# Four spreading products on all 128 rows of TensorE, and a new order of the steps on every engine

### What is the reference?

```
def layer(x, attn, ffn):
    xn = layernorm(x)
    return x + attn(xn) * silu(ffn(xn))

# layer 0: causal attention with rotary positions; ffn: one of 8 experts by argmax
scores = einsum('bsh,eh->bse', xn, gate_w); onehot = one_hot(argmax(scores), 8)
ffn0 = xn + einsum('bsef,bse->bsf', einsum('bsh,efh->bsef', xn, expert_w), onehot)

# layer 1: full attention with biases and slopes; ffn: two of 8 experts, each 128 -> 256 -> 128
topw, topi = top_k(softmax(xn @ Wg), 2); topw /= sum(topw)
h = relu(einsum('nd,edf->enf', xn, W1)); y = einsum('enf,efd->end', h, W2)
ffn1 = einsum('ne,end->nd', combine, y)     # combine: the two weights, zero elsewhere
```

### What was edited?

The row table `ohT` of layer 1 gets 128 partitions instead of 8; VectorE clears it once at the start, ScalarE waits for that and writes its first 8 partitions as before. The "near" products contract over all 128 rows (with the whole column of the identity) instead of over 8, and the scheduler treats them as of the all-rows form. All values of `RANK` are replaced, which gives another order of steps on every engine and another assignment of PSUM banks. No step is added or left out but the memset.

```
--- before.py
+++ after.py
@@ -132,14 +132,15 @@
 SLACK = {PE: 0.0, ACT_E: 0.0, DVE: 0.0, POOL: 0.083, SP: 0.0}
 STICK = 0.3
 RANK = {
-    "k": (-109.69, -26.84), "mT": (-32.19, -80.42), "layer": 100.0, "chain": (-96.46, -211.97),
-    "lo": (-54.83, 33.68), "sel": (117.61, -28.49), "mx": (-79.3, 25.68), "st": (-47.04, -59.01),
-    "pv": (-13.46, -145.95), "oc": (-140.18, -32.75), "oT": (-312.64, 67.37), "v": (94.89, 34.61),
-    "gate": (22.79, -93.41), "gate2": (43.33, 175.57), "gate2_each": (1.71, 73.24), "bc": (0.02, 39.31),
-    "xe": (3.59, 0.61), "xe_each": (0.68, 67.09), "y0": (-62.34, 3.82), "h": (-0.81, 34.45), "y1": (-2.12, 22.21),
-    "hid": 170.98, "slopes": -19.0, "gating": (-143.79, 78.96), "tail": (81.34, 258.52), "reader": (-55.48, 81.62),
-    "piece": -20.54, "kz": (32.15, 151.66), "fixed": -142.67, "half": 188.41, "path": 60.31, "near": 7.72,
-    "near_each": -3.09, "later": -47.06, "zero": 76.38, "ones": (-217.71, 163.54),
+    "k": (-161.87, -1206.69), "mT": (-212.62, -963.46), "layer": -764.29, "chain": (-310.75, -1181.69),
+    "lo": (1818.67, -2668.9), "sel": (1286.75, 1138.45), "mx": (-528.3, 110.76), "st": (1302.36, -294.7),
+    "pv": (-357.81, 695.19), "oc": (-223.61, 1882.26), "oT": (1234.89, -418.34), "v": (1869.11, -158.55),
+    "gate": (460.7, -1111.26), "gate2": (2061.45, 383.29), "gate2_each": (-599.84, 282.48), "bc": (4.45, -749.49),
+    "xe": (747.9, -490.48), "xe_each": (-283.75, -381.0), "y0": (-303.04, 1107.7), "h": (-284.05, 158.25),
+    "y1": (427.95, -116.54), "hid": 1367.85, "slopes": 1295.35, "gating": (479.22, -702.54),
+    "tail": (1230.0, 1331.86), "reader": (-368.17, -591.01), "piece": 376.44, "kz": (-1055.77, -1048.2),
+    "fixed": -401.89, "half": 837.57, "path": 539.72, "near": -1345.97, "near_each": -105.47, "later": -128.94,
+    "zero": 261.04, "ones": (-1082.33, -1559.43),
 }
 
 
@@ -353,12 +354,12 @@
 
 def row_group(step):
 
-    return step[3] if step[0] == "sel" else 0 if step[0] == "near" else None
+    return step[3] if step[0] == "sel" else None
 
 
 def form_of(step):
 
-    return 1 if step[0] in ("sel", "near") else 2 if step[0] == "pv" else 0
+    return 1 if step[0] == "sel" else 2 if step[0] == "pv" else 0
 
 
 def list_schedule():
@@ -603,7 +604,7 @@
               ("logit", "shift", "eq", "val", "oh1", "oh2", "exp", "rest", "shift2", "both", "share")}
         lgs = {n: sb(f"gs_{n}", [P, NBLK]) for n in ("max", "vmax", "max2", "vmax2", "csum", "rcsum")}
         weight = [sb(f"weight{l}", [P, NBLK, E]) for l in LAYERS]
-        ohT = [sb(f"ohT{l}", [E, SEQ]) for l in LAYERS]
+        ohT = [sb("ohT0", [E, SEQ]), sb("ohT1", [P, SEQ])]
         spread = [sb(f"spread{e}", [P, SEQ]) for e in range(E)]
         hid = [sb(f"hid{i}", [P, HCOLS]) for i in range(HID)]
         y_sum, y_sig = ([packed["rope"][:, 0:SEQ], sb("y_prod", [P, SEQ])], [packed["rope"][:, SEQ:2 * SEQ], xnT[0][:]])
@@ -709,7 +710,7 @@
                     c = cols_of(t)
                     if step == steps_of(SP, ("bc", l, t))[0]:
                         sp.wait_ge(*W.emptied(("ohT", l, t)))
-                        sp.dma_start(rows_dram[l][:, c], ohT[l][:, c]).then_inc(rows_stored[l, t], 16)
+                        sp.dma_start(rows_dram[l][:, c], ohT[l][0:E, c]).then_inc(rows_stored[l, t], 16)
                         sp.wait_ge(rows_stored[l, t], 16)
                     if l == 1:
                         sp.wait_ge(*y0_step.at(("y0", 0, t, e)))
@@ -873,7 +874,7 @@
                     t, e = step[2:]
                     pe.wait_ge(*W.emptied(("ohT", l, t)))
                     W.take(pe, step)
-                    pe.matmul(bank[:, 0:HCOLS], ident[0:E, e:e + 1].to_broadcast([E, P]), ohT[l][:, cols_of(t)], start=True, stop=True)\
+                    pe.matmul(bank[:, 0:HCOLS], ident[:, e:e + 1].to_broadcast([P, P]), ohT[l][:, cols_of(t)], start=True, stop=True)\
                       .then_inc(full, 1)
                 elif kind == "h":
                     t, e, f = step[2:]
@@ -966,7 +967,9 @@
                 elif kind == "ohT":
                     c = cols_of(step[2])
                     act.wait_ge(*W.filled(step))
-                    nc.scalar.copy(ohT[l][:, c], W.bank(step)[0:E, c]).then_inc(W.free_sem(step), 1)
+                    if l == 1:
+                        act.wait_ge(zeroed, 2)
+                    nc.scalar.copy(ohT[l][0:E, c], W.bank(step)[0:E, c]).then_inc(W.free_sem(step), 1)
                 elif kind == "gate2":
                     t = step[2]
                     b = blocks_of(t)
@@ -1027,6 +1030,7 @@
             dve.memset(warm_in[:], 0.0).then_inc(warm_set, 1)
             dve.memset(neg_half[:], -0.5).then_inc(halves, 1)
             dve.memset(max_part[:].bitcast(F32), 0.0).then_inc(zeroed, 1)
+            dve.memset(ohT[1][:], 0.0).then_inc(zeroed, 1)
 
             def gate_op(l, t, n):
 
```

### What does the profiler show before the change?

One profiled execution on the slowest core, in us unless ns is written; L12 is line 12 of the kernel. 1 busy time (PEld: TensorE's weight loads), 2 busy tenths in 40 slices (PEclk: granted clock), 3 DMA queues, 4 the chain that ended last, 5 costly groups with the idle time before them and its releaser, 6 DMA issues.

```text
span 168.9 us, 4096 instructions; the slowest of 8 cores (164.2 to 168.9 us)
## 1 busy us (share of the span) xinstructions
PE 158.0 (94%) x1250; PEld 123.9 (73%) x1250; DVE 119.5 (71%) x368; ACT 103.7 (61%) x240; POOL 47.7 (28%) x93
## 2 busy tenths in 40 slices
PE   7649989999999999999998999999999999999991
PEld 3238767879698967857875886889879878786850
DVE  6655959998899898375558895898929884961132
ACT  5820599645293728976367257888359916676940
POOL 5650000478996311220160014700000000400003
PEclk9956999999999999999999999999999999999999
DMA  5871024433990000003420261000000000000001
GB/s 122 234 269 20 0 50 98 139 77 106 251 411 25 0 4 0 4 0 70 104 51 19 55 201 53 0 0 4 0 4 2 0 4 0 0 4 0 0 0 62
DMA packets 7387, 10.31 MB, mean 61 GB/s; under 512 B 900, under 2 KB 6404, under 8 KB 7112
## 3 DMA queue, kind: packets, MB, share of 16 engines
q1 hardware_dynamic: 7216, 9.93, 20.9%
q10 hardware_dynamic: 152, 0.14, 0.3%
HBM read 8.36 MB, written 0.29 MB: 51 GB/s over the span
## 4 chain that ended last, share of the span: by engine, by line
PE 80%; DVE 9%; ACT 3%; DMA 2%; issue 2%; POOL 1%; POOLq 0%; ACTq 0%; DVEq 0%
PE bank L810 15%; PE bank L794 15%; PE bank L828 15%; PE bank L884 8%; PE bank L893 8%; PE bank L870 4%; PE bank L749 4%; DVE bank L1180 3%; DMA x_in<-in_x 2%; PE bank L837 2%; DVE xn L1106 2%; PE bank L758 2%; PE bank L802 2%; ACT k_heads L953 1%; PE bank L876 1%
## 5 line engine op out<-in xcount | busy, mean ns | idle before, releaser
L983 ACT ACTIVATE probs<-bank 128x512 f32<-128x512 f32 (+1 forms) x112 | 55.3, 573 | 8.8 <-PE bank L810 6.9
L794 PE MATMUL bank<-k_heads,q_rows 128*128 128x512 f32 (+3 forms) x128 | 51.8, 435 | 1.1 <-ACT k_heads L953 1.0
L1183 DVE TENSOR_REDUCE row_max<-bank 128x1 f32<-128x512 f32 x64 | 42.2, 688 | 12.1 <-PE bank L794 11.2
L810 PE MATMUL bank<-q_maxed,k_heads 128*128 128x256 f32 x224 | 41.5, 290 | 0.2
L810 PEld LDWEIGHTS bank<-q_maxed,k_heads 128*128 128x128 f32 x224 | 36.4, 189 | 5.2 <-issue 1.2
L1180 DVE CUSTOM_DVE_ANT_0 bank<-bank,in_second_s 128x256 f32<-128x256 f32 (+1 forms) x64 | 30.2, 514 | 3.9 <-PE bank L794 3.3
L794 PEld LDWEIGHTS bank<-k_heads,q_rows 128*128 128x128 f32 x128 | 22.8, 189 | 5.1 <-issue 3.2
L828 PE MATMUL bank<-probs,v_ext 128*32 128x256 f32 (+1 forms) x448 | 25.5, 367 | 0.0
L1267 POOL CAST max_part<-row_max 128x8 fp32r<-128x8 f32 x16 | 3.2, 198 | 76.3 <-DVE row_max L1183 49.8
L1010 ACT ACTIVATE hid<-bank 128x256 f32<-128x256 f32 x32 | 12.3, 395 | 14.9 <-PE bank L884 14.4
L1283 POOL TENSOR_TENSOR spread<-xnT,spread 128x256 f32<-128x256 f32 x28 | 19.8, 737 | 3.8 <-DMA spread<-expert_rows 3.8
(11 more groups left out here) (124 smaller groups left out, 190.0 us busy)
## 6 DMA issues: line engine op xcount, KB each, us to landing
spread<-expert_rows SPq DMA_DIRECT2D x28, 128.0 KB, 3.6
in_w_s<-in_w SPq DMA_DIRECT2D x2, 1024.0 KB, 8.8
k_heads<-k_rows SPq DMA_DIRECT2D x8, 96.0 KB
in_second_s<-in_second SPq DMA_DIRECT2D x1, 645.5 KB, 8.5
in_rope_s<-in_rope SPq DMA_DIRECT2D x1, 512.0 KB, 5.9
in_expert_s<-in_expert SPq DMA_DIRECT2D x1, 512.0 KB, 9.3
k_heads<-k_rows SPq DMA_DIRECT2D x4, 72.0 KB
in_rows_s<-in_rows SPq DMA_DIRECT2D x1, 258.5 KB, 6.6
```

Of the source, the lines that this page charges most:

```text
L794: mm = pe.matmul(bank[:, c:c + n], q_rows[:, g, P * qb:P * qb + P], k_heads[:, g, m, 0:n], start=True, stop=True)
L810: mm = pe.matmul(bank[:, c:c + queries(t, q0)], k_heads[:, g, m, P * kb:P * kb + P], q_maxed[:, g, q0:HCOLS * (t + 1)], start=True, stop=True)
L983: nc.scalar.activation(probs_of(l, g, t)[:, i, m, 0:n], W.bank(step)[:, 0:n], ACT.Exp, scale=1.0 / SQRT_DK)\
L1183: ins = dve.tensor_reduce(most, scores, AX.X, ALU.max)
```

### How fast was the old version?

| | us |
|---|---|
| time, median of 3 runs (lowest to highest) | 170.66 (170.43 to 171.91) |
| span of the profiled execution, slowest core | 168.9 |
| spans of all cores | 164.2 to 168.9 |
| TensorE busy | 158.0 (94%) |
| VectorE busy | 119.5 (71%) |
| ScalarE busy | 103.7 (61%) |
| GpSimd busy | 47.7 (28%) |

### What happened to the run time?

Slower: a run takes 0.54% more time than it did.

Measured beside each other in 20 runs each, the kernel before took a median of 171.70 us and the changed one 172.12 us. The ratio is 1.0054 (95% interval 1.0027 to 1.0080): slower by half a per cent, where 169.9 us against 170.66 us had been forecast, a gain of 0.4%. Medians here are of all runs; ratios, and means over runs, are of fast runs alone, without those in which one die ran longer at a lower clock or the time was over 1.5% above the fastest.

What follows compares the result with a forecast made beforehand. The prediction took TensorE to bound the kernel. About 0.8 us less in its dense middle and nothing at either end gave 170.66 - 0.8 = 169.9 us, range 167.0 to 172.8.

Steps and rivals of the forecast that it cites:

- the dense middle: TensorE's stretch from 16 to 155 us, idle for 1.6 us; the new order was to save about 0.8 us there.
- a new wait behind GpSimd or VectorE: At the start, TensorE's work put behind something else: costs 3 us, giving 173.5 us; slower by over 1% had chance 0.25.
- the new shape is worth 0.2 us either way: Four spreading products over 128 rows: same streaming time, fewer form changes but no overlap with 32-row products; 0.2 us either way.
- the memset of 0.44 us is absorbed by the wait for the second half of the input: At the start, the added 0.44 us memset fits in VectorE's 1.41 us idle wait for input, so costs nothing.

### Why was the prediction wrong?

**The main cause is one order on GpSimd.** The new ranks make GpSimd multiply the spread rows of layer 0's second half as 4, 6, 7, 5, 3, 2, 1, 0, while they are loaded as 0 to 7. The next row maxima, which TensorE needs, stand behind the multiplication of row 7, whose load lands last (at 51.32 us on the slowest core). TensorE then idled 1.17 us of the 45 to 56 us on average, where it had idled 0.07, and 1.90 us before one product on the slowest core. With these eight multiplications put in load order, and nothing else changed, the idle time fell to 0.18 us and the kernel took 0.9883 times the time of before, against 1.0026 for the changed kernel on the same chip (1.0054 in the first measurement). The same edit in a changed kernel that has the old 8-row products and no memset took it from 1.0041 to 0.9940. Moving just the multiplication of row 7 ahead of those maxima in the kernel before made that kernel slower, 1.0071 times.

**The step that failed: TensorE bounds the dense middle, a new order shrinks or grows its gaps there, and this brings 0.8 us.** The sum took half of the 1.6 idle us of TensorE off and had no term for a new wait there. The gaps did shrink: outside the 45 to 56 us, TensorE's idle time from 17 to 155 us fell from 1.69 to 0.57 us on the mean core, by 1.12 us. But the new wait for GpSimd took 1.10 us, and more on the slowest core. Without the inverted order the changed kernel is 1.2% faster than before, 2.0 us; with the old products as well it is 0.6% faster, about 1.0 us, so by this estimate about half of the 2.0 us belongs to the orders and the rest to the shape. That TensorE idled 1.6 us over 139 showed that little kept it waiting in the order of before; it didn't show how much slack GpSimd and the queue of loads had in that order, or would have in another. The forecast did name a new wait behind GpSimd or VectorE as the way to a slower kernel, but placed it at the start, where two collided operations caught the eye, and priced it at 3 us (its own terms give 170.66 + 3 = 173.7 us, not 173.5). That the change stayed within 1% after all is luck: a gain of 1.2% and a wait that cost more than that nearly cancelled, and neither size was forecast.

**The metric multiplies such a wait.** Putting the multiplications in load order took 1.37 us off the mean core, but 2.60 off the slowest, and with the old products, compared across two chips, 1.37 and 1.70. The wait is uneven: in one execution of the changed kernel the idle time near 50 us was 0.00 us on one core and 4.00 us on another, and the mean over the cores was 1.17, 1.29 and 0.43 us in three executions of kernels with the inverted order. The time is that of the slowest core.

**That the new shape is worth 0.2 us either way was wrong.** Two things were mis-sized. The products themselves, at the full clock, take 0.54 us longer over 128 rows in the old order, where they stand among 32-row products (2.46 us against 1.92 from the first of them to the step behind), and 0.53 us less in the new order, where they stand among full ones (2.22 against 2.75). And the clock had no term, as the trace that was read was of one core whose clock stood at 1.00 throughout the middle. Three of the eight cores before (1, 2 and 7) had a granted clock of 0.50, that is 1.2 GHz, from 76 to 78 us, right behind the 8-row products. With 128 rows no core had it. In the new order that was worth 1.7 us to a core that fell (89.1 us from the second normalisation of layer 1 to the end, against 87.4). In the old order gain and loss cancel: the new shape alone took 1.0033 times the kernel before (0.9995 to 1.0071). In the new order, with the multiplications in load order, the time was 0.9940 with the old shape and 0.9883 with the new, about 0.6% apart.

**That the memset of 0.44 us is absorbed by the wait for the second half of the input was half right.** It took 0.48 us. In the first profiled execution it was absorbed on six of eight cores, but on cores 1 and 3 the input had landed by then. The last projection of layer 0 began at 15.65, 14.81, 15.04 and 15.42 us on average in four profiled executions with the memset, and at 14.81, 14.45, 14.46 and 14.51 us in four without it. The difference of the means is 0.67 us, more than the memset takes, and the first two of these numbers are of one and the same kernel; the memset's own share isn't settled.

**The balance of one execution each.** On the mean core the start lost 0.84 us, the wait near 50 us cost 1.10, the rest of layer 0 gained 0.56, and the last stretch gained 0.69; the sum is the 0.69 us by which the mean span grew. In the second execution of the changed kernel the two stretches behind the start came out the same (64.67 and 87.22 us), but the start lost nothing, and the mean span was 166.70 us, 0.15 below the kernel before. Over the runs on one chip the mean core took 166.60 us against 166.82 before and the slowest 169.80 against 168.84: what the changed kernel loses there it loses on the slowest core and not on the mean one.

**Left open.** How much of the late landing is due to the two 1 MB weight loads queued right behind the rows wasn't tried, nor was the opposite repair, loading the rows in the order in which GpSimd wants them. Why the clock fell on some cores and not on others of the same kernel isn't known.

### What carries over to other kernels?

When all orders of a kernel are redrawn, compare for every in-order engine the order in which it consumes loads with the order in which they are issued: a consumer that starts with the last-issued load holds up all that stands behind it, and the bottleneck engine may be among those waiting. A scheduler's one fixed latency for a load can hide this: the last load took 9.98 us from issue to landing on the slowest core, where the schedule has 7.6, and how long TensorE waited for it differed from core to core. Look at the granted clock of every core, not just the slowest one's, before a small product is priced by its columns alone, and at what stands beside it on TensorE (the same change of shape cost 0.54 us in one order and gained 0.53 us in another), and judge a wait by its worst core when the metric is the slowest.

### What did the hardware show that was not expected?

Behind eight passes over 8 rows the granted clock fell on some cores, while TensorE counted as busy all the time. On core 1 of the kernel before they ran from 72.5 to 74.5 us; behind them the clock was 0.85 from 74 to 76 us and 0.50 from 76 to 78, and TensorE was busy for all of these 4 us:

```profile
72.85 1.67 PE L876 MATMUL bank<-ohT,ident 8*128 8x256 f32 x7
...
76.62 1.91 PE L893 MATMUL bank<-hid,in_w_s 128*128 128x256 f32 x4
```

The last four passes took 1.91 us; on core 4 of the kernel before, at the full clock, the same four took 1.03 us (from 80.06 us). In the four profiled kernels with 8-row products 13 of 32 cores (3, 4, 3 and 3) fell behind them to between 0.50 and 0.56 in a stretch of 2 us; in the four with 128-row products none of 32 did. Three of these kernels have a counterpart that differs in this shape and its memset alone, and in each of the three pairs only the one with 8 rows lost its clock there. The two levels seen, 0.50 and 1.00, agree with the Trainium skill, "TensorE: Matmul & The Clock Gate", section "What's actually happening", which gives 1.2 and 2.4 GHz and says that activity is what releases the throttle. By which feature of the 8-row products the clock comes down isn't shown by these runs.
